# Low halves of the edge features made during the experts' first layers, and one message tile in eight summed whole

## The diff under test

During each expert's first layer, for each of its ten tiles, one group of edge features is loaded, rounded by ScalarE, subtracted by GpSimd, and its low half stored to DRAM (`edge_attr_low`). In the edge stage the low half is loaded beside the features, and GpSimd's subtraction there is gone. The buffers used overlay the staging buffer of the experts' weights, so these load and split later than before, in the aggregation. One message tile in eight, not one in four, is summed whole. Some small semaphores are merged.

```diff
 def whole(r):
-    return r % 4 == 1
+    return r % 8 == 1
...
+        edge_attr_ahead = at(X_AT, "edge_attr_ahead", [P, 2, D])
+        edge_attr_ahead_split = at(X_AT + 4096, "edge_attr_ahead_split", [P, 2, D], F32R)
+        edge_attr_low = nc.dram_tensor("edge_attr_low", [GROUPS, P, D], F32)
...
+            def load_ahead(m):
+                need(sp, edge_attr_ready, m - 1)
+                sp.dma_start(edge_attr_ahead[:, m % 2], edge_attr[m]).then_inc(edge_attr_arrived[m % 2], 16)
+            def store_low(m):
+                sp.wait_ge(edge_attr_ready, m + 1)
+                sp.dma_start(edge_attr_low[m], edge_attr_ahead_split[:, m % 2].bitcast(F32)).then_inc(edge_attr_low_moved[m % 2], 16)
             for e in range(NE):
-                if e + 1 < NE:
-                    load_first(e + 1, 0)
+                sp.wait_ge(expert_w_first_ready, 2 * e + 2)
+                load_ahead(e * NT)
+                load_ahead(e * NT + 1)
                 for n in range(NT):
                     store_h(e * NT + n)
+                    if n >= 1:
+                        store_low(e * NT + n - 1)
+                        if n + 1 < NT:
+                            load_ahead(e * NT + n + 1)
                 if e + 1 < NE:
+                    store_low((e + 1) * NT - 1)
+                    for i in (0, 1):
+                        sp.wait_ge(edge_attr_low_moved[i], 16 * (e + 1) * NT // 2)
+                    load_first(e + 1, 0)
...
             def load_attr(group, b):
-                need(sp, edge_attr_ready, group - 1)
+                need(sp, edge_attr_hi, group - 1, H_EDGE)
                 sp.dma_start(edge_attr_raw[:, b], edge_attr[bass.ds(group, 1)].rearrange("a p f -> (a p) f")).then_inc(edge_attr_arrived[b], 16)
+                need(sp, edge_embedded, 4 * (group - 1))
+                sp.dma_start(edge_attr_split[:, b, 1].bitcast(F32), edge_attr_low[bass.ds(group, 1)].rearrange("a p f -> (a p) f")).then_inc(edge_attr_low_moved[b], 16)
...
+            def ahead_lo(m):
+                g.wait_ge(edge_attr_hi, m + 1)
+                g.tensor_tensor(edge_attr_ahead_split[:, m % 2], edge_attr_ahead[:, m % 2], edge_attr_ahead_split[:, m % 2].bitcast(F32),
+                                ALU.subtract).then_inc(edge_attr_ready, 1)
...
-                if t % 4 == 0 and t > 0:
-                    attr_lo(t // 8, (t // 4) % 2)
...
+            def ahead_hi(m):
+                a.wait_ge(edge_attr_arrived[m % 2], 16 * (m // 2 + 1))
+                need(a, edge_attr_low_moved[m % 2], 16 * (m // 2))
+                nc.scalar.copy(edge_attr_ahead_split[:, m % 2], edge_attr_ahead[:, m % 2]).then_inc(edge_attr_hi, 1)
...
                 for n in range(NT):
                     h_hi(e * NT + n)
                     if n + 2 < NT:
                         xa_hi(e * NT + n + 2)
-                if e + 1 < NE:
-                    first_weights_hi(e + 1, 0)
+                    ahead_hi(e * NT + n)
...
                 if r % 4 == 0:
-                    need(pe, edge_attr_ready, 8 * j + r // 4 + 1)
+                    need(pe, edge_attr_hi, 8 * j + r // 4 + 1, H_EDGE)
+                    need(pe, edge_attr_low_moved[(r // 4) % 2], 16 * (4 * j + r // 8 + 1), L_EDGE)
```

More of the change, by code:

```diff
@@ L54 @@
 FREE_PLACE = (N_NODES + P - 1) // P
+GROUPS = ET // 4
 EPS = 1e-5
@@ L88, in whole @@
 def whole(r):
-    return r % 4 == 1
+    return r % 8 == 1
 def splits(j, r):
-    return 2 * EPW * 3 // 4 * j + sum(not whole(i) for i in range(r + 1)) - sum(not whole(i) for i in range(r + 1, 0))
+    return 2 * EPW * 7 // 8 * j + sum(not whole(i) for i in range(r + 1)) - sum(not whole(i) for i in range(r + 1, 0))
 def parts(t):
@@ L396, in build @@
         GEN_W = NT
-        GEN_G = ET // 4
-        GEN_EA, GEN_GA = 16 * (ET // 8), 16 * (ET // 8)
+        H_EDGE, L_EDGE = GROUPS, 16 * (GROUPS // 2)
+        GEN_G, GEN_HI = GROUPS, 2 * GROUPS
+        GEN_EA, GEN_GA = 16 * GROUPS, 16 * (ET // 8)
         x_loaded = sem("x_loaded")
@@ L450, in build @@
         layer_output_ready = sem("layer_output_ready")
-        b_edge_loaded = sem("b_edge_loaded")
         w_edge_loaded = sem("w_edge_loaded")
@@ L462, in build @@
         edge_attr_ready = sem("edge_attr_ready")
+        edge_attr_low_moved = [sem(f"edge_attr_low_moved_{i}") for i in range(2)]
         gather_index_ready = sem("gather_index_ready")
@@ L471, in build @@
         edge_window_copied = sem("edge_window_copied")
-        eps_loaded = sem("eps_loaded")
         one_plus_eps_ready = sem("one_plus_eps_ready")
@@ L616, in _ @@
                     load_routed(1)
+                    store_low(NE * NT - 1)
                 for n in range(NT):
@@ L620, in _ @@
                         load_routed(n + 2)
-                    if n == 1 and e + 1 < NE:
+                    if n == 3 and e + 1 < NE:
                         load_first(e + 1, 1)
@@ L638, in _ @@
                 sp.dma_start(bias1_second[:, PLACE[1][i]], b1[i, 1].partition_broadcast(P)).then_inc(expert_bias_first_loaded, 16)
+            for i in (0, 1):
+                sp.wait_ge(edge_attr_low_moved[i], L_EDGE)
             back = slot_outputs[0:2 * NP, :].rearrange("(j n p) f -> n p j f", j=2, n=NT)
@@ L655, in _ @@
                 sp.dma_start(bias_gamma_beta2[:, i], row.partition_broadcast(P)).then_inc(l2_vectors_loaded, 16)
-            sp.dma_start(b_edge_row[:], b_edge.partition_broadcast(P)).then_inc(b_edge_loaded, 16)
-            sp.dma_start(one_plus_eps[:, 0:1], eps.partition_broadcast(P)).then_inc(eps_loaded, 16)
+            sp.dma_start(b_edge_row[:], b_edge.partition_broadcast(P)).then_inc(l2_vectors_loaded, 16)
+            sp.dma_start(one_plus_eps[:, 0:1], eps.partition_broadcast(P)).then_inc(l2_vectors_loaded, 16)
             sp.dma_start(w_edge_raw[:, 1], w_edge).then_inc(w_edge_loaded, 16)
@@ L665, in _ @@
                         sp.dma_start(edge_attr_raw[:, g], edge_attr[g]).then_inc(edge_attr_arrived[g], 16)
+                        sp.dma_start(edge_attr_split[:, g, 1].bitcast(F32), edge_attr_low[g]).then_inc(edge_attr_low_moved[g], 16)
                 sp.wait_ge(table_rows_ready, n + 1)
@@ L789, in _ @@
             g.iota(node_int[:], pattern=[[P, NT]], base=0, channel_multiplier=1).then_inc(route_constants, 1)
+            def ahead_lo(m):
+                g.wait_ge(edge_attr_hi, m + 1)
+                g.tensor_tensor(edge_attr_ahead_split[:, m % 2], edge_attr_ahead[:, m % 2], edge_attr_ahead_split[:, m % 2].bitcast(F32),
+                                ALU.subtract).then_inc(edge_attr_ready, 1)
+            for m in range(2 * NT):
+                ahead_lo(m)
             g.wait_ge(routes_ready, 1)
@@ L793, in _ @@
             for n in range(NT):
+                if n >= 7:
+                    ahead_lo(2 * NT + n - 7)
                 for j in (0, 1):
@@ L797, in _ @@
                                          records[:, j, n, :], None).then_inc(slot_table_written, 16)
+            for m in range(2 * NT + 3, NE * NT):
+                ahead_lo(m)
             g.wait_ge(slot_rows_loaded, 16)
@@ L841, in _ @@
                 g.tensor_tensor(outer_shift[:, n % 2, 1:2], outer_shift[:, n % 2, 0:1], outer_rstd[:, n % 2, 1:2], ALU.mult).then_inc(outer_shift_done, 1)
[L844 to L848, removed]
             g.wait_ge(src_index_loaded, 16)
@@ L1072, in _ @@
                         xa_hi(e * NT + n + 2)
-                if e + 1 < NE:
-                    first_weights_hi(e + 1, 0)
+                    ahead_hi(e * NT + n)
                 for n in range(NT):
                     agg_scaled(e * NT + n)
-                    if e + 1 < NE and n == 2:
+                    if e + 1 < NE and n == 1:
+                        first_weights_hi(e + 1, 0)
+                    if e + 1 < NE and n == 5:
                         first_weights_hi(e + 1, 1)
-                    if e + 1 < NE and n in (4, 5):
-                        xa_hi((e + 1) * NT + n - 4)
+                    if e + 1 < NE and n in (6, 7):
+                        xa_hi((e + 1) * NT + n - 6)
                     if e + 1 == NE and 1 <= n <= 5:
@@ L1164, in attr_hi @@
             def attr_hi(i, b):
-                a.wait_ge(edge_attr_arrived[b], 16 * i + 16)
+                a.wait_ge(edge_attr_arrived[b], L_EDGE + 16 * i + 16)
                 need(a, edge_embedded, 4 * (2 * i + b - 1))
@@ L1611, in _ @@
                 if e + 1 < NE:
-                    first_weights_lo(e + 1, 0)
                     if e == 0:
@@ L1616, in _ @@
                         route()
+                    first_weights_lo(e + 1, 0)
                     first_weights_lo(e + 1, 1)
@@ L1675, in _ @@
             x2_lo(NT - 1)
-            v.wait_ge(eps_loaded, 16)
+            v.wait_ge(l2_vectors_loaded, 80)
             nc.vector.tensor_scalar(one_plus_eps[:, 1:2], one_plus_eps[:, 0:1], 1.0, None, ALU.add).then_inc(one_plus_eps_ready, 1)
-            v.wait_ge(l2_vectors_loaded, 48)
-            v.wait_ge(b_edge_loaded, 16)
             for i in (0, 1):
```

(2 more changed lines are left out.)

## What the kernel has to compute

```python
# layer 2: for each expert e, layer 0 is made for all nodes
h = relu(aggr(x) @ Wl[e, 0] + bl[e, 0] + x @ Wr[e, 0])   # then aggr(h), and layer 1 for the chosen nodes only
# layer 4
edge_emb = edge_attr @ W_edge + b_edge                    # (20000, 128) @ (128, 512)
msg = relu(x[src] + edge_emb)
aggr = segment_sum(msg, dst, 1250)
h = x + aggr                                              # (1 + eps) x + aggr; then an MLP of two parts
```

## The kernel as it stood

| | us |
|---|---|
| time, median of 3 runs (lowest to highest) | 1466.32 (1463.82 to 1466.95) |
| profiled execution: its own time | 1464.98 |
| profiled execution: span | 1463.3 |
| TensorE busy in the span | 1361.9 |
| VectorE busy | 841.9 |
| ScalarE busy | 510.0 |
| GpSimd busy | 422.8 |
| edge stage: first embedding to last sum | 929.4 to 1181 |

### Profiler output for the unedited kernel

One profiled execution on the slowest core, in us unless ns is written; L12 is line 12 of the kernel. 1 busy time (PEld: TensorE's weight loads), 2 busy tenths in 40 slices (PEclk: granted clock), 3 DMA queues, 4 the chain that ended last, 5 costly groups with the idle time before them and its releaser, 6 DMA issues.

```text
span 1463.3 us, 18614 instructions
## 1 busy us (share of the span) xinstructions
PE 1361.9 (93%) x6325; PEld 1076.2 (74%) x6325; DVE 841.9 (58%) x1458; ACT 510.0 (35%) x859; POOL 422.8 (29%) x562
## 2 busy tenths in 40 slices
PE   6889999999999999999995999599999979999996
PEld 4667887888888888878884788366566657778884
DVE  7767634423524315333334749688999847996555
ACT  7761213232322323332222522245555532332220
POOL 1001100000031000124442312688888833432111
PEclk9999899999999999999997999799999999999998
DMA  3011111122122221553444401577777740100111
GB/s 118 1 44 59 53 49 59 44 94 80 58 87 80 90 70 51 217 193 130 154 139 156 149 15 73 196 253 246 247 252 251 227 154 37 43 22 22 44 43 51
DMA packets 61679, 159.12 MB, mean 109 GB/s; under 512 B 9504, under 2 KB 10016, under 8 KB 58912
## 3 DMA queue, kind: packets, MB, share of 16 engines
q1 hardware_dynamic: 42880, 98.76, 19.3%
q0 software_dynamic: 18720, 59.30, 12.7%
HBM read 120.45 MB, written 37.57 MB: 108 GB/s over the span
## 4 chain that ended last, share of the span: by engine, by line
PE 61%; DVE 14%; POOL 10%; DMA 6%; issue 5%; ACT 3%; SPq 0%; DVEq 0%; POOLq 0%; ACTq 0%
PE banks L2120 12%; PE banks L2096 8%; PE banks L2098 8%; PE banks L2097 8%; PE banks L2044 3%; PE banks L2084 3%; POOL gathered_more L855 3%; POOL gathered L855 3%; PE banks L2162 3%; PE banks L2164 3%; PE banks L2163 3%; DMA gathered<-x_table,src_index 2%; POOL edge_attr_split L846 2%; DMA gathered_more<-x_table,src_index 2%; PE banks L1955 2%
## 5 line engine op out<-in xcount | busy, mean ns | idle before, releaser
L2120 PE MATMUL banks<-h_split,adj_src_dst 128*128 128x512 f32 x800 | 182.5, 389 | 0.0
L2120 PEld LDWEIGHTS banks<-h_split,adj_src_dst 128*128 128x128 f32 x800 | 150.1, 188 | 31.0
L2096 PE MATMUL banks<-w_first,x_agg_split 128*128 128x512 f32 x400 | 156.7, 392 | 1.1 <-DVE x_agg_split L1475 1.0
L2097 PE MATMUL banks<-w_first,x_agg_split 128*128 128x512 f32 x400 | 155.7, 389 | 0.0
L2098 PE MATMUL banks<-w_first,x_agg_split 128*128 128x512 f32 x400 | 155.7, 389 | 0.0
L2096 PE MATMUL banks<-w_hi,split 128*128 128x512 f32 x312 | 127.9, 410 | 6.5 <-DVE split L1817 5.0
L2098 PE MATMUL banks<-w_hi,split 128*128 128x512 f32 x312 | 123.2, 395 | 0.0
L2097 PE MATMUL banks<-w_lo,split 128*128 128x512 f32 x312 | 123.1, 395 | 0.0
L1492 DVE TENSOR_TENSOR h_nodes<-banks,bias_first 128x512 f32<-128x512 f32 x40 | 27.7, 692 | 133.7 <-PE banks L2098 133.7
L796 POOL DMA_INDIRECT slot_table<-records,slot_of x20 | 21.1, 1057 | 270.2 <-DVE place_f L1578 237.2
L1180 ACT ACTIVATE messages<-banks 128x512 fp32r<-128x512 f32 x118 | 70.7, 599 | 76.7 <-DVE banks L1777 76.4
(11 more groups left out here) (303 smaller groups left out, 3055.3 us busy)
## 6 DMA issues: line engine op xcount, KB each, us to landing
h_rows<-h_nodes SPq DMA_DIRECT2D x40, 256.0 KB, 2.0
agg_rows<-agg_nodes SPq DMA_DIRECT2D x40, 256.0 KB, 2.0
edge_attr_raw<-in_edge_attr_dram SPq DMA_DIRECT2D x40, 256.0 KB, 2.7
w_stage<-in_w_dram SPq DMA_DIRECT2D x9, 1024.0 KB, 5.2
w_routed_raw<-in_w_dram SPq DMA_DIRECT2D x8, 1024.0 KB, 7.7
w_raw<-in_w_dram SPq DMA_DIRECT2D x32, 256.0 KB, 3.9
rows_back<-slot_outputs SPq DMA_DIRECT2D x10, 512.0 KB, 4.1
x_for_residual<-x_spill SPq DMA_DIRECT2D x20, 256.0 KB, 2.5
```

What stands on the lines that cost most here:

```text
L2096: nc.tensor.matmul(out, xh[:, c], wh[:, k, :], start=start and k == 0, stop=False)
L2097: nc.tensor.matmul(out, xh[:, c], wl[:, k, :], start=False, stop=False)
L2120: last = nc.tensor.matmul(psum_bank[2 + m % 2], adj_src_dst[:, k, n * P:(n + 1) * P], h_split[:, half, k], start=k == 0 and half == 0, sto ...
```

## A guess before measuring

GpSimd was taken to bound the edge stage at 6.3 us a group. Gains of 24 x 0.27 + 14 x 0.62, about 15 us, or 17 us with an earlier first gather, gave 1449 us, range 1439 to 1458.

## Measured

Run time went down by 1.0%.

| | before | after |
|---|---|---|
| time, median (lowest to highest), us | 1466.32 (1463.82 to 1466.95) | 1451.58 (1448.29 to 1452.40) |
| ratio of after to before, with 95% interval | | 0.9898 (0.9879 to 0.9917) |
| profiled execution: its own time / span, us | 1464.98 / 1463.3 | 1452.40 / 1450.7 |
| us per group of four tiles: first 7 groups / 24 with weights / last 6 | 6.18 / 6.35 / 6.34 | 5.90 / 6.02 / 5.84 |

What follows compares the result with a forecast made beforehand.

Steps and rivals of the forecast that it cites:

- GpSimd as the bound before: Edge stage: one 1.31 us subtraction and four gathers on GpSimd bound each group of four tiles at 6.3 us.
- VectorE as the next bound: Edge stage after the change: VectorE needs about 5.9 us a group with weights; 6.0 us expected for 24 such groups.
- The packing of VectorE: Edge stage: VectorE operations start 0.60 us apart, so pack to about 5.9 us a group with weights, 5.3 without.
- The groups without weights: Edge stage: some 14 groups without weight splitting would take 5.65 us each, gaining 14 x 0.62 us.
- The transfers as nearly full: Edge stage: transfers, at a share of 0.76 to 0.78, get one load more per six, near full at 5.7 us.
- An earlier first gather: Edge stage: a somewhat earlier first gather would raise the gain from about 15 us to 17 us.
- Nothing for the moved work: Experts' first layers: TensorE bounds and ScalarE, GpSimd and the queues have room, so no cost was counted.
- Fewer whole tiles: Edge stage: one message split in eight tiles adds half a VectorE operation a group; TensorE gets back about 0.25 us.

## Afterwards

### Why the prediction was right, and where its terms were off

The main cause: GpSimd paced the edge stage, and the change took its subtraction of 1.3 us per group of four tiles out of it. With this part alone, and the share of whole tiles as before, the kernel took 0.9907 of the time before; with the share changed alone, 0.9998 (interval 0.9980 to 1.0017). The change as made measured 0.9898, 1466.32 to 1451.58 us.

- GpSimd as the bound before, at 1.3 + 4 x 1.25 = 6.3 us a group: right. The groups took 6.18 to 6.35 us in the trace, and GpSimd's subtractions started 6.17 us apart or more, most of them 6.17 to 6.21, while it waited for VectorE for only 6 us of the stage.
- VectorE as the next bound, 0.3 us a group below GpSimd: right for the 24 groups in which weights are split. 6.0 us was forecast, and 6.02 came; VectorE is busy 126.77 of 130 us there. TensorE is close behind: with one whole tile in four, where VectorE has half an operation a group less and TensorE is busy 126.78 of 130 us, these groups took 5.91. This term gave 24 x (6.35 - 6.02) = 7.9 us (6.5 forecast).
- The packing of VectorE rested on its operations starting 0.60 us apart although each is shown 0.68 to 0.70 us long. The Trainium skill, Perfetto Trace Analysis, section Optimizing Scalar/DVE Operations, says that the write acknowledgement in a shown latency overlaps with the next instruction. The trace agrees: the two kinds of operation start 0.60 us apart in the kernel after.
- The groups without weights were mis-sized. 5.65 us was forecast, with TensorE as their bound and VectorE packed to 5.3; they took 5.90 and 5.84. That gave 7 x 0.28 + 6 x 0.50 = 5.0 us where 14 x 0.62 = 8.7 had been counted. 5.65 left nothing for the waits of the two engines on each other. VectorE's operations held these groups up as well: with its low-half operation cut to half the columns they went to 5.38 in the last six, and with half an operation a group less (one whole tile in four) to 5.75, though TensorE then had more to do. Whether VectorE's occupancy or the length of its step ahead of TensorE's matmul held them is not settled. And TensorE needed less than the 5.65 read off its busy time: with the low-half operation cut to half the columns the groups with weights took 5.49 us each with TensorE busy 129.60 of 130 us. The busy time of an engine that waits often was taken for its need.
- The transfers as nearly full at 5.7 us a group: wrong (and the 5.65 forecast for the groups without weights lay below it). Without the loads of low halves the kernel took 1452.09 us, and the groups with weights 6.04; and with VectorE relieved the stage ran at 5.49 us a group, with all its transfers.
- An earlier first gather, counted with 2 us: wrong. The gather itself started 0.5 us earlier (932.21 and 932.69 us of the spans), but the first message matmul of the stage came 1.2 us later (941.06 and 939.87). In the kernel before, GpSimd had done its first subtraction and then waited for the table to be stored, so there was nothing to save; and VectorE's first addition, which waits for the first gather to land, came 5.2 us after that gather's start where it had been 4.3:

In the timeline of the kernel before:

```profile
928.02 1.27 POOL L846 TENSOR_TENSOR edge_attr_split<-edge_attr_raw,edge_attr_split 128x512 fp32r<-128x512 f32 x1
...
932.69 1.04 POOL L855 DMA_INDIRECT gathered<-x_table,src_index x1 [3.40 <-DMA x_table<-table_rows]
...
937.02 0.70 DVE L1777 TENSOR_TENSOR banks<-banks,gathered 128x512 f32<-128x512 f32 x1 [3.70 <-DMA gathered<-x_table,src_index]
...
939.87 0.79 PE L2246 MATMUL banks<-messages,onehot_dst_r 128*128 128x512 f32 x1 [5.04 <-DVE messages L1755]
```

In the timeline of the kernel after:

```profile
932.21 1.04 POOL L888 DMA_INDIRECT gathered<-x_table,src_index x1 [4.42 <-DMA x_table<-table_rows]
...
937.41 0.70 DVE L1812 TENSOR_TENSOR banks<-banks,gathered 128x512 f32<-128x512 f32 x1 [4.58 <-DMA gathered<-x_table,src_index]
...
941.06 0.79 PE L2281 MATMUL banks<-messages,onehot_dst_r 128*128 128x512 f32 x1 [8.34 <-DVE messages L1790]
```

- Nothing for the moved work in the experts' first layers: right. The tiles follow at 5.44 us before and after, and the experts take 401.4 us in both.
- Fewer whole tiles were counted as half an operation more for VectorE and 0.25 us less for TensorE. TensorE's 0.25 us fits: nearly full, it needed 5.75 us a group with one whole tile in four (29.65 of 30 us busy) and 5.49 with one in eight, in the run with VectorE's low halves cut to half. With VectorE's operations holding the stage up, the exchange is a loss: in one trace of each the edge stage is 216.7 us with one whole tile in four and 220.7 us with one in eight. In the whole time this is not told apart (1450.78 and 1451.58 us).

The total came out near the forecast of 1449 us, 14.7 us of gain where 17 were forecast. That is partly luck: the groups with weights gave 1.4 us more than was counted, which made up for part of the 3.7 us missing in the groups without weights and the 2 us of the first gather, and in the profiled pair the gain was 12.6 us.

### What to carry to other kernels

Work moved off the engine that paces a stage pays only down to the next engine, so price each engine per unit of work (here a group of tiles) and add what the change itself puts on the next one: here 1.3 us came off GpSimd and about 0.3 us a group of that reached the time in the middle of the stage. Take an engine's need from the spacing of its operations back to back or from a run in which it is full, not from its busy time while it waits. A second edit that relieves an engine which is not the bound, such as fewer whole tiles here, should be tried alone and against the bound of after.

### What the runs showed of the hardware

The transfers were not near their end at a share of 0.9: with VectorE relieved the same queues moved 336 GB/s at a share of 0.96, where 247 GB/s at 0.77 had been read as nearly full at 5.7 us a group. GpSimd's subtraction of 128x512 took 1.30 us amid the edge stage, where VectorE was busy more than nine tenths of the time, and 1.29 us in the first layers, where VectorE was busy less than two thirds (33.10 of 52 us). VectorE's operations kept their 0.68 to 0.70 us when the subtraction left. No slowing of one by the other shows in these two traces. The gathers landed later among the added loads, in 5.2 us in the median where it had been 3.8, while GpSimd's time for each stayed 0.95 us.
